# K and Q parts split side by side, with casts on ScalarE, stores on SyncE and reads in 4 KB runs

## The chip, the cores and the metric

The kernel runs on one core of one Trainium2 chip. Times are microseconds of device time for one execution. The engines are PE (TensorE), DVE (VectorE), ACT (ScalarE), POOL (GpSimd) and SP (SyncE). SP and ACT also issue DMAs, shown as SPq and ACTq. A stretch of the trace is given in microseconds from the start of the span.

## The reference, cut to what matters

Two layers follow one another on 8 sequences of 512 tokens with 128 channels, each with a residual. Layer 0 is a gated delta-rule recurrence and a mixture of experts. Layer 1 is an attention whose heads come from a reshape that mixes tokens and channels, and a nested attention whose output weights are cut to the first 128, 64, 32 and 16 channels for four quarters of the tokens. The change touches only how Q and K of layer 1 get to their scores:

```
Q = (X @ Wq + bq).reshape(N, 16, L, 8);  K = (X @ Wk + bk).reshape(N, 16, L, 8)
scores = einsum('neax,nebx->neab', Q * scale, K * scale);  A = softmax(scores, axis=2)
Out = einsum('neab,neax->neax', A, V)
```

V enters by the sum of each row of A alone, so only the scores need Q and K.

## The kernel before

One batch (one sequence of 512 tokens) is worked after another, channels on partitions and tokens along them. The order of the work is written out by hand for each engine; semaphores (`Signal`) join them, and while a batch is in layer 1, pieces of the next batch's layer 0 (gates, convolutions, decays, first inverses) are placed between its instructions. There is no planner.

The fp32 scores are made of bf16 products. Q and K are each written as a sum of three bf16 parts, largest first, and six products of parts are added by the contraction: six groups of rows on the partitions, the part for each group given by `Q_PARTS = (0, 0, 1, 0, 1, 2)` and `K_PARTS = (0, 1, 0, 2, 1, 0)`. Because a head mixes tokens and channels, the parts must change their layout, and that is done through DRAM.

In the attention of a batch this goes as follows. PE projects K, Q and V (line 926) and then runs 24 warming matmul passes (`keep_warm`, line 556). VectorE adds the bias and scales K (`project`, line 1668), casts it to the first part (1656), subtracts that part (1658), casts the rest (1660), subtracts (1662) and casts again (1664). Then it does the same for Q. Each instruction waits for the one before it. `attn_spread(sp, b, 1)` on SP stores K's parts as they come (line 347, six stores of 128 KB, since a part that serves several groups is stored several times) and then reads them back (line 353) in three DMAs of 256 KB: 16 partitions, one run of 16 KB each. `attn_spread(sc, b, 0)` does the same for Q on ACT. After K's read SP stores the next batch's gates (`gate_stores`, line 399 on). POOL copies K head by head into a layout for the weight load (line 1879, first two heads for the first pair of scores), and PE's scores (line 943) wait for the reads of Q and for POOL. VectorE takes the minimum of each pair (1684), ACT exponentiates (1261).

The nested attention has the same pattern: `project` on VectorE, `nested_spread(sc, b, 1)` for K on ACT and `nested_spread(sp, b, 0)` for Q on SP. Three stores of 128 KB a side (line 362) are followed by six reads of 128 KB (line 367: 16 partitions, one run of 8 KB each). PE projects (977, 982), runs 20 warming passes, and starts the nested scores (996) when all twelve reads have landed.

## Time and profile before

| | us |
|---|---|
| median of 3 runs (3360.6 to 3378.8) | 3367.95 |
| the profiled execution, its own time | 3361.72 |
| span of the profiled execution | 3359.9 |
| PE busy | 2739.7 (82%) |
| DVE busy | 1874.9 (56%) |
| ACT busy | 1387.7 (41%) |
| POOL busy | 646.9 (19%) |

The mean granted TensorE clock is 0.895 of full speed. A busy share is an average over stages with different limits; the chain of waits follows the work back from the last instruction, at each step to what released it, and so tells where time is set. "Landing" of a DMA is the time from its issue to its completion. Eight batches repeat one pattern, about 400 us each; where one of them is shown, it is the third. The last batch has no next one to prepare.

### The profile page before, as it was taken

What the parts mean: (1) busy time and instruction counts of PE and PEld (TensorE: products, weight loads), DVE (VectorE), ACT (ScalarE), POOL (GpSimd) and SP (SyncE); (2) the same over time, 40 slices, a digit from 0 to 9 for tenths busy, and PEclk for the clock granted to TensorE, in tenths of its full rate; (3) what the DMA queues carried; (4) which work ended last, traced back from release to release, by engine and by line L of the source; (5) the groups of instructions that cost most, each with busy time, mean ns of one, the idle gap of its engine ahead of it and who ended that gap; (6) DMA issues with size and microseconds to landing.
All of it is one profiled execution on the core that took longest, in us unless ns stands there. A gap on an engine that the chain in (4) does not pass through costs nothing.

```text
span 3359.9 us, 91252 instructions
## 1 busy us (share of the span) xinstructions
PE 2739.7 (82%) x39796; PEld 1438.0 (43%) x39796; DVE 1874.9 (56%) x3509; ACT 1387.7 (41%) x3035; POOL 646.9 (19%) x700
## 2 busy tenths in 40 slices
PE   3488888897878978788887879888788897887977
PEld 1375225642266413664236532375224742256412
DVE  4445675465653766537655466545575465654355
ACT  1243444435334363343633436344354434444252
POOL 0131121221121211312113121131122211112210
PEclk8699889998899988999879988799888998899987
DMA  3201222012320123203131122211222012320111
GB/s 102 62 15 48 46 64 49 14 48 48 66 48 11 48 49 73 47 4 82 39 76 22 49 42 58 50 22 49 46 58 54 14 48 47 64 46 12 62 27 32
DMA packets 224670, 154.72 MB, mean 46 GB/s; under 512 B 179208, under 2 KB 206088, under 8 KB 216592
## 3 DMA queue, kind: packets, MB, share of 16 engines
q1 hardware_dynamic: 210832, 126.85, 16.0%
q10 hardware_dynamic: 13440, 22.03, 3.9%
q8 instruction: 314, 5.14, 0.6%
q14 instruction: 84, 0.69, 0.1%
HBM read 107.85 MB, written 41.21 MB: 44 GB/s over the span
## 4 chain that ended last, share of the span: by engine, by line
PE 64%; DVE 18%; DMA 7%; issue 6%; ACT 3%; SPq 1%; ACTq 1%; DVEq 0%; POOL 0%
PE bank L955 7%; PE bank L664 5%; PE bank L1017 4%; PE bank L943 4%; PE bank L556 4%; PE bank L892 4%; PE bank L683 3%; PE bank L883 3%; PE bank L884 3%; PE bank L620 3%; DMA heads_scratch<-arenaB 3%; PE bank L996 3%; PE bank L1031 2%; PE bank L679 2%; PE bank L650 2%
## 5 line engine op out<-in xcount | busy, mean ns | idle before, releaser
L1261 ACT ACTIVATE arenaB<-bank,arenaB 128x512 f32<-128x512 f32 x512 | 346.9, 685 | 234.2 <-DVE arenaB L1684 227.9
L1684 DVE TENSOR_REDUCE arenaB<-bank 128x2 f32<-128x1024 f32 x256 | 311.5, 1222 | 227.2 <-PE bank L943 227.2
L1464 DVE TENSOR_TENSOR arenaB<-bank,W 128x256 f32<-128x256 f32 x384 | 159.7, 423 | 339.9 <-PE bank L664 334.3
L664 PE MATMUL bank<-arenaB 64*64 64x64 f32 x6144 | 249.3, 234 | 68.5 <-DVE arenaA L1508 51.3
L1409 DVE SCALAR_TENSOR_TENSOR arenaA<-bank,W,arenaA 128x511 f32<-128x511 f32 (+2 forms) x384 | 286.5, 748 | 22.8 <-ACT arenaA L1102 4.7
L955 PE MATMUL bank<-arenaB 128*1 128x512 f32 x1024 | 274.1, 629 | 22.3 <-DVE arenaB L1689 22.3
L683 PE MATMUL bank<-arenaB 64*64 64x64 f32 x6144 | 251.5, 235 | 30.8 <-DVE arenaB L1464 16.6
L556 PE MATMUL bank<-W 128*128 128x512 f32 x548 | 275.2, 642 | 0.0
L943 PE MATMUL bank<-arenaA,arenaB 48*128 48x512 bf16 x512 | 172.7, 428 | 122.0 <-DMA arenaA<-heads_scratch 113.1
L1874 POOL TENSOR_TENSOR arenaB<-arenaB,arenaA 128x512 f32<-128x512 f32 x120 | 152.1, 1273 | 618.2 <-DMA arenaA<-comb_scratch 377.3
L664 PEld LDWEIGHTS bank<-arenaB 64*64 64x64 f32 x6144 | 222.6, 147 | 92.8 <-DVE arenaA L1508 59.0
L1115 ACT ACTIVATE arenaB<-bank 128x256 f32<-128x256 f32 x384 | 147.0, 385 | 269.4 <-PE bank L683 220.1
L683 PEld LDWEIGHTS bank<-arenaB 64*64 64x64 f32 x6144 | 222.9, 146 | 40.1 <-DVE arenaB L1464 24.6
L1760 DVE TENSOR_REDUCE mq<-bank 128x1 f32<-128x512 f32 x256 | 166.8, 688 | 111.2 <-PE bank L996 103.2
L1282 ACT ACTIVATE arenaB<-bank 128x512 f32<-128x512 f32 x256 | 143.0, 594 | 118.8 <-PE bank L1031 118.6
L1239 ACT ACTIVATE arenaB<-bank,W 128x512 f32<-128x512 f32 x136 | 93.5, 687 | 236.0 <-PE bank L884 235.9
L1120 ACT ACTIVATE arenaB<-bank 128x256 f32<-128x256 f32 x384 | 133.0, 384 | 129.9 <-PE bank L683 125.6
L943 PEld LDWEIGHTS bank<-arenaA,arenaB 48*128 48x128 bf16 x512 | 31.8, 99 | 356.9 <-issue 183.3
L1843 POOL TENSOR_TENSOR arenaB<-arenaB,glB 128x512 f32<-128x512 f32 x56 | 58.4, 1043 | 636.4 <-DVE arenaB L1503 571.8
L996 PE MATMUL bank<-arenaA 96*128 96x512 bf16 x256 | 145.1, 591 | 38.6 <-issue 20.6
L679 PE MATMUL bank<-arenaB 64*64 64x64 f32 x4096 | 169.5, 238 | 5.9 <-issue 4.0
L1803 POOL TENSOR_TENSOR arenaB<-W,tc 128x512 f32<-128x512 f32 x64 | 66.0, 1053 | 510.8 <-DVE x L1787 281.6
(230 smaller groups left out, 5129.2 us busy)
## 6 DMA issues: line engine op xcount, KB each, us to landing
arenaA<-comb_scratch SPq DMA_DIRECT2D x24, 1280.0 KB, 9.1
l_scratch<-arenaB SPq DMA_DIRECT2D x32, 512.0 KB, 2.7
arenaB<-gamma_scratch SPq DMA_DIRECT2D x16, 640.0 KB, 7.9
arenaB<-eg_scratch SPq DMA_DIRECT2D x32, 256.0 KB, 9.8
A<-l_scratch SPq DMA_DIRECT2D x512, 4.0 KB, 1.8
arenaB<-x_scratch SPq DMA_DIRECT2D x512, 4.0 KB
arenaA<-eg_scratch SPq DMA_DIRECT2D x16, 512.0 KB, 7.5
arenaB<-gamma_scratch SPq DMA_DIRECT2D x16, 384.0 KB, 5.7
```

The lines of the kernel that those rows point to most:

```text
L556: pe.matmul(ps[bank][:, :], w("ident"), w("wqkv", 0, 512), start=True, stop=True)
L664: mm = pe.matmul(cell(bank, res_half(e, g), q), L[c][s, q, :], T[s, q, :], start=True, stop=True)
L679: pe.matmul(cell(TB if c else ZB, tok_half(e, g), q), Zk, Wm[s, q, :], start=True, stop=True)
L683: mm = pe.matmul(cell(ZB if c else TB, res_half(e, g), q), Wm[s, q, :], Zk, start=True, stop=True)
L943: mm = pe.matmul(ps[PAIR_BANK[p % 3] + i % 2][:, :], KXe[u][0:48, 512 * (i % 4) + 128 * k:512 * (i % 4) + 128 * k + 128], QX[0:48, :, 32 * ...
L955: mm = pe.matmul(ps[4 + p // 8 % 2][32 * j:32 * j + 1, :], zrec[:, i % 8:i % 8 + 1], Ering[i % 8], start=(p % 8 < 2), stop=(p % 8 >= 6))
L996: pe.matmul(ps[2 + i % 2][:, :], QH[0:96, h, 128 * q:128 * q + 128], KH[0:96, h, :], start=True, stop=True).then_inc(b_s.sem, 1)
L1261: ex = sc.activation(Ering[i % 8], ps[PAIR_BANK[p % 3] + t][:, :], ACT.Exp, bias=mcol[:, i % 8:i % 8 + 1], scale=-1.0, accum_out=zcol[:, i ...
L1409: ve.scalar_tensor_tensor(conv_out(t)[:, sh:S], conv_bank(t)[:, 0:S - sh], w("convw", KSZ * ORDER[t] + j, KSZ * ORDER[t] + j + 1), conv_ou ...
L1464: ve.tensor_tensor(Wm[:, 4 * g:4 * g + 4, :], group(bank, g).rearrange("a (q t) -> a q t", q=4), mask, ALU.mult).then_inc(w_ev.sem, 1)
L1684: ve.tensor_reduce(mcol[:, 2 * (p % 4):2 * (p % 4) + 2], both(bank), AX, ALU.min).then_inc(a_m.sem, 1)
L1760: ve.tensor_reduce(mq[:, i:i + 1], ps[2 + i % 2][:, :], AX, ALU.min).then_inc(b_m.sem, 1)
```

## The change

- In `project`, K and Q are worked side by side. VectorE scales K, then Q, then subtracts for K, for Q, for K, for Q. The third part is written in bf16 by the second subtraction. The casts to the first and second parts are done by ACT (`casts`), which signals VectorE and SP. Q's remainder gets a buffer of its own, `r2`.
- All stores are issued by SP (`attn_stores`, `nested_stores`), in the order K, Q of part 0, K, Q of part 1, K, Q of part 2.
- Behind them SP reads Q and ACT reads K (`attn_reads`, `nested_reads`); in the nested attention, too, ACT reads K and SP reads Q, as before.
- Each attention read of 256 KB becomes two of 128 KB, each with two separate runs of 4 KB for each of 16 partitions. The nested reads keep their form.
- Waits on the split count to 6 in place of 12; waits on the attention's reads count to 96 in place of 48.

```diff
-        slot[0] += 4
+        slot[0] = 28
+        r2 = take(1)
...
-        a_mm, a_dve, a_act = Signal("attn_proj_mm", 3), Signal("attn_split", 12), Signal("attn_v", 1)
+        a_mm, a_dve, a_act = Signal("attn_proj_mm", 3), Signal("attn_split", 6), Signal("attn_v", 1)
+        a_cast, b_cast = Signal("attn_cast", 4), Signal("b_cast", 4)
         a_wr = [Signal(f"a_part{i}_stored", 16 * (3 - i % 3)) for i in range(6)]
         b_wr = [Signal(f"b_part{i}_stored", 16) for i in range(6)]
-        a_in = [Signal(f"attn_spread_{l}", 3 * 16) for l in "qk"]
+        a_in = [Signal(f"attn_spread_{l}", 6 * 16) for l in "qk"]
...
-        def attn_spread(eng, b, t):
-
-            parts, order, rows_in, k0 = ((qsp, Q_PARTS, QXrow, 6), (ksp, K_PARTS, KXrow, 0))[t]
+        def attn_stores(sp, b):
+
             for part in range(3):
-                eng.wait_ge(a_dve.sem, a_dve.at(b, k0 + 2 * part + 2))
-                for i in range(6):
-                    if order[i] == part:
-                        eng.dma_start(head_d[t, 128 * i:128 * i + 128, :], parts[part]).then_inc(a_wr[3 * t + part].sem, 16)
+                for t in (1, 0):
+                    if part < 2:
+                        sp.wait_ge(a_cast.sem, a_cast.at(b, 2 * part + 2 - t))
+                    else:
+                        sp.wait_ge(a_dve.sem, a_dve.at(b, 6 - t))
+                    for i in range(6):
+                        if (Q_PARTS, K_PARTS)[t][i] == part:
+                            sp.dma_start(head_d[t, 128 * i:128 * i + 128, :], (qsp, ksp)[t][part]).then_inc(a_wr[3 * t + part].sem, 16)
+
+        def nested_stores(sp, b):
+
+            for part in range(3):
+                for t in (1, 0):
+                    if part < 2:
+                        sp.wait_ge(b_cast.sem, b_cast.at(b, 2 * part + 2 - t))
+                    else:
+                        sp.wait_ge(b_dve.sem, b_dve.at(b, 6 - t))
+                    sp.dma_start(part_d[3 * t + part, :, :], (qsp, ksp)[t][part]).then_inc(b_wr[3 * t + part].sem, 16)
+
+        def attn_reads(eng, b, t):
+
+            order, rows_in = ((Q_PARTS, QXrow), (K_PARTS, KXrow))[t]
             eng.wait_ge(f2_mm.sem, f2_mm.at(b, NE))
             for g in ((0, 1, 2), (0, 2, 1))[t]:
                 for i in (2 * g, 2 * g + 1):
                     stored = a_wr[3 * t + order[i]]
                     eng.wait_ge(stored.sem, stored.at(b, stored.per))
-                eng.dma_start(rows_in[16 * g:16 * g + 16, :],
-                              head_d[t, 256 * g:256 * g + 256, :].rearrange("(x g) t -> x (g t)", g=16)
-                              ).then_inc(a_in[t].sem, 16)
-
-        def nested_spread(eng, b, t):
-
-            parts, order, rows_in, k0 = ((qsp, Q_PARTS, QHrow, 6), (ksp, K_PARTS, KHrow, 0))[t]
-            for part in range(3):
-                eng.wait_ge(b_dve.sem, b_dve.at(b, k0 + 2 * part + 2))
-                eng.dma_start(part_d[3 * t + part, :, :], parts[part]).then_inc(b_wr[3 * t + part].sem, 16)
+                for a in range(2):
+                    eng.dma_start(rows_in[16 * g:16 * g + 16, :].rearrange("x (b a z) -> x b a z", b=2, a=2)[:, :, a, :],
+                                  head_d[t, 256 * g:256 * g + 256, :].rearrange("(x b a g) t -> x b a (g t)", b=2, a=2, g=4)[:, :, a, :]
+                                  ).then_inc(a_in[t].sem, 16)
+
+        def nested_reads(eng, b, t):
+
+            order, rows_in = ((Q_PARTS, QHrow), (K_PARTS, KHrow))[t]
...
-                attn_spread(sp, b, 1)
+                attn_stores(sp, b)
+                attn_reads(sp, b, 0)
...
-                nested_spread(sp, b, 0)
+                nested_stores(sp, b)
+                nested_reads(sp, b, 0)
...
-                pe.wait_ge(a_in[0].sem, a_in[0].at(b, 48))
-                pe.wait_ge(a_dve.sem, a_dve.at(b, 12))
+                pe.wait_ge(a_in[0].sem, a_in[0].at(b, 96))
+                pe.wait_ge(a_dve.sem, a_dve.at(b, 6))
...
+            def casts(b, from_dve, cast):
+                sc.wait_ge(from_dve.sem, from_dve.at(b, 1))
+                sc.activation(ksp[0], ks, ACT.Copy).then_inc(cast.sem, 1)
+                sc.wait_ge(from_dve.sem, from_dve.at(b, 2))
+                sc.activation(qsp[0], qs, ACT.Copy).then_inc(cast.sem, 1)
+                sc.wait_ge(from_dve.sem, from_dve.at(b, 3))
+                sc.activation(ksp[1], r1, ACT.Copy).then_inc(cast.sem, 1)
+                sc.wait_ge(from_dve.sem, from_dve.at(b, 4))
+                sc.activation(qsp[1], r2, ACT.Copy).then_inc(cast.sem, 1)
...
+                casts(b, a_dve, a_cast)
                 sc.wait_ge(a_mm.sem, a_mm.at(b, 3))
                 sc.activation(vT, ps[4][:, :], ACT.Identity, bias=w("bv")).then_inc(a_act.sem, 1)
                 if follow:
                     gate_decay(b + 1)
-                attn_spread(sc, b, 0)
+                attn_reads(sc, b, 1)
...
                 layer_norm(b, 3)
-                nested_spread(sc, b, 1)
+                casts(b, b_dve, b_cast)
+                nested_reads(sc, b, 1)
...
-                def split(sig, k0, src, parts):
-
-                    ve.tensor_copy(parts[0], src).then_inc(sig.sem, 1)
-                    ve.wait_ge(sig.sem, sig.at(b, k0 + 1))
-                    ve.tensor_tensor(r1, src, parts[0], ALU.subtract).then_inc(sig.sem, 1)
-                    ve.wait_ge(sig.sem, sig.at(b, k0 + 2))
-                    ve.tensor_copy(parts[1], r1).then_inc(sig.sem, 1)
-                    ve.wait_ge(sig.sem, sig.at(b, k0 + 3))
-                    ve.tensor_tensor(r1, r1, parts[1], ALU.subtract).then_inc(sig.sem, 1)
-                    ve.wait_ge(sig.sem, sig.at(b, k0 + 4))
-                    ve.tensor_copy(parts[2], r1).then_inc(sig.sem, 1)
-                    ve.wait_ge(sig.sem, sig.at(b, k0 + 5))
-
-                def project(sig_mm, sig, bank, bias, k0, dst, parts, scale):
-                    ve.tensor_scalar(dst, ps[bank][:, :], bias, scale, ALU.add, ALU.mult).then_inc(sig.sem, 1)
-                    ve.wait_ge(sig.sem, sig.at(b, k0 + 1))
-                    split(sig, k0 + 1, dst, parts)
+                def project(ready, done, cast, k_bias, q_bias, k_scale, q_scale):
+
+                    ve.wait_ge(ready.sem, ready.at(b, 1))
+                    ve.tensor_scalar(ks, ps[2][:, :], k_bias, k_scale, ALU.add, ALU.mult).then_inc(done.sem, 1)
+                    ve.wait_ge(ready.sem, ready.at(b, 2))
+                    ve.tensor_scalar(qs, ps[3][:, :], q_bias, q_scale, ALU.add, ALU.mult).then_inc(done.sem, 1)
+                    ve.wait_ge(cast.sem, cast.at(b, 1))
+                    ve.tensor_tensor(r1, ks, ksp[0], ALU.subtract).then_inc(done.sem, 1)
+                    ve.wait_ge(cast.sem, cast.at(b, 2))
+                    ve.tensor_tensor(r2, qs, qsp[0], ALU.subtract).then_inc(done.sem, 1)
+                    ve.wait_ge(cast.sem, cast.at(b, 3))
+                    ve.tensor_tensor(ksp[2], r1, ksp[1], ALU.subtract).then_inc(done.sem, 1)
+                    ve.wait_ge(cast.sem, cast.at(b, 4))
+                    ve.tensor_tensor(qsp[2], r2, qsp[1], ALU.subtract).then_inc(done.sem, 1)
 
                 scale = float(np.float32(1.0 / np.sqrt(128)))
-                ve.wait_ge(a_mm.sem, a_mm.at(b, 1))
-                project(a_mm, a_dve, 2, bqk[:, 1:2], 0, ks, ksp, scale)
-                ve.wait_ge(a_mm.sem, a_mm.at(b, 2))
-                project(a_mm, a_dve, 3, bqk[:, 0:1], 6, qs, qsp, -scale)
+                project(a_mm, a_dve, a_cast, bqk[:, 1:2], bqk[:, 0:1], scale, -scale)
...
-                project(b_mm, b_dve, 2, bqk[:, 3:4], 0, ks, ksp, 1.0)
-                ve.wait_ge(b_mm.sem, b_mm.at(b, 2))
-                project(b_mm, b_dve, 3, bqk[:, 2:3], 6, qs, qsp, -scale)
+                project(b_mm, b_dve, b_cast, bqk[:, 3:4], bqk[:, 2:3], 1.0, -scale)
```

## Rows read from the trace of the kernel before

**Rows 1.** The page's chain that ended last, shares of the span by line.

```profile
PE bank L955 7%; PE bank L664 5%; PE bank L1017 4%; PE bank L943 4%; PE bank L556 4%; PE bank L892 4%; PE bank L683 3%; PE bank L883 3%; PE bank L884 3%; PE bank L620 3%; DMA heads_scratch<-arenaB 3%; PE bank L996 3%; PE bank L1031 2%; PE bank L679 2%; PE bank L650 2%
```

**Rows 2.** Waits of PE, whole run: line, released by: us in total, times, longest.

```profile
PE bank L943 <- DMA arenaA<-heads_scratch: 113.1, 8, 15.3
...
PE bank L996 <- issue: 20.6, 7, 3.7
```

**Rows 3.** The chain, third batch, K/Q split to first scores: start, us, what.

```profile
1183.00 12.87 DMA heads_scratch<-arenaB
...
1195.94 6.50 DMA arenaA<-heads_scratch
...
1202.49 1.05 PE bank L943 x2
```

**Rows 4.** The chain, same stretch of the last batch.

```profile
3184.51 0.76 DVE arenaB L1668
...
3190.26 8.50 DMA heads_scratch<-arenaB
...
3207.30 1.05 PE bank L943 x2
```

**Rows 5.** Timeline, third batch: start, busy us, engine, line, what.

```profile
1175.67 0.74 DVE L1668 TENSOR_SCALAR arenaB<-bank,head_biases 128x512 f32<-128x512 f32 x1
...
1176.91 2.77 SPq L347 DMA_DIRECT2D heads_scratch<-arenaB  x6
...
1176.90 0.69 ACT L1251 ACTIVATE arenaB<-bank,W 128x512 f32<-128x512 f32 x1 [3.51 <-PE bank L926]
...
1177.61 1.28 ACT L1098 ACT_TABLE_LOAD   x1
...
1180.53 2.98 ACTq L347 DMA_DIRECT2D heads_scratch<-arenaB  x6
...
1189.54 4.51 POOL L1879 COPY arenaB<-arenaA 48x512 bf16<-48x512 bf16 x8 [26.01 <-DMA arenaA<-heads_scratch]
...
1189.60 6.65 ACTq L353 DMA_DIRECT2D arenaA<-heads_scratch  x3
```

**Rows 6.** Timeline, third batch, the nested K/Q spread.

```profile
1271.98 3.01 PE L977 MATMUL bank<-xn,W 128*128 128x128 f32 x16 [1.36 <-DVE xn L1734]
...
1277.55 2.81 ACTq L367 DMA_DIRECT2D arenaA<-parts_scratch  x6
...
1278.42 2.69 SPq L362 DMA_DIRECT2D parts_scratch<-arenaB  x3
...
1283.38 3.40 SPq L367 DMA_DIRECT2D arenaA<-parts_scratch  x6
```

**Rows 7.** The chain, third batch, end of the nested spread.

```profile
1277.06 11.47 PE bank L556 x20
...
1288.53 2.84 issue
```

**Rows 8.** Line 353 on ACT, last batch: the three Q reads.

```profile
DMA to landing us min/median/max: 4.5/6.2/7.5
```

**Rows 9.** Line 367 on ACT, third batch: the six nested K reads, landing.

```profile
DMA to landing us min/median/max: 3.4/4.7/5.9
```

**Rows 10.** Line 347 on SP, whole run: landing of the K stores.

```profile
DMA to landing us min/median/max: 1.7/1.8/1.9
```

**Rows 11.** Stage of the weights' load: busy by engine, PEclk, DMA share, GB/s.

```profile
8.00:12.00 4.00, 0.00 (x0) 0.00 (x0) 0.00 (x0) 0.00 (x0) 0.00 (x0) 1.00 1.06 451
```

**Rows 12.** The same columns, the third batch's wait and the scores behind it.

```profile
1190.00:1202.40 12.40, 0.00 (x0) 0.00 (x0) 0.00 (x0) 0.00 (x0) 4.05 (x8) 0.51 0.80 67
```

**Rows 13.** Single lines: ns min/median/max, first and last start.

```profile
L1658 DVE TENSOR_TENSOR arenaB<-arenaB x32: 691/693/694, 372.9 to 3285.8; 128x512 f32<-128x512 f32 x32
...
L1065 ACT ACTIVATE sq<-xc x24: 629/629/630, 295.5 to 3273.3; 128x512 f32<-128x512 f32 x24
```

**Rows 14.** SP's queue, third batch, the first row-sum store.

```profile
1222.77 0.60 SPq L494 DMA_DIRECT2D rowsum_scratch<-arenaB  x1
```

More of the change, by code:

```diff
@@ L328, in build @@
         b_xn = Signal("nested_affine", 2)
-        b_mm, b_dve, b_pool, b_v = Signal("b_proj_mm", 3), Signal("b_split", 12), Signal("b_vpad", 3), Signal("b_v_ready", 4)
+        b_mm, b_dve, b_pool, b_v = Signal("b_proj_mm", 3), Signal("b_split", 6), Signal("b_vpad", 3), Signal("b_v_ready", 4)
         b_dma = Signal("b_spread", 12 * 16)
@@ L988, in _ @@
                 pe.wait_ge(b_dma.sem, b_dma.at(b, 12 * 16))
-                pe.wait_ge(b_dve.sem, b_dve.at(b, 12))
+                pe.wait_ge(b_dve.sem, b_dve.at(b, 6))
                 pe.wait_ge(b_v.sem, b_v.at(b, 4))
@@ L1735, in _ @@
                 scale = float(D) ** -0.5
-                ve.wait_ge(b_mm.sem, b_mm.at(b, 1))
-                project(b_mm, b_dve, 2, bqk[:, 3:4], 0, ks, ksp, 1.0)
-                ve.wait_ge(b_mm.sem, b_mm.at(b, 2))
-                project(b_mm, b_dve, 3, bqk[:, 2:3], 6, qs, qsp, -scale)
+                project(b_mm, b_dve, b_cast, bqk[:, 3:4], bqk[:, 2:3], 1.0, -scale)
                 if follow:
@@ L1874, in _ @@
                     po.tensor_tensor(act[j % 3], hid[j % 3], combB[:, j - 2, :], ALU.mult).then_inc(f_pool.sem, 1)
-                po.wait_ge(a_in[1].sem, a_in[1].at(b, 48))
+                po.wait_ge(a_in[1].sem, a_in[1].at(b, 96))
                 for g in range(H1):
@@ L1897, in _ @@
                 if b < B - 1:
-                    po.wait_ge(b_dve.sem, b_dve.at(b, 12))
+                    po.wait_ge(b_dve.sem, b_dve.at(b, 6))
                     first_chunks(b + 1)
```

## The prediction

> **What bounds the kernel now.** I read the chain of waits first. By line it is spread thin, but one entry is no work at all: the stores of the split parts to DRAM, 3% of the span [rows 1]. The table of PE's waits then puts a size on the stretch: PE stands 113.1 us, once per batch, before its first attention scores (line 943), waiting for Q read back from DRAM. Before the nested scores (line 996) it stands another 20.6 us in seven batches, put down to "issue" because the released semaphore is not named [rows 2]. Those two waits are all that this change can reach.
>
> In the third batch the chain shows the first wait from inside. The last Q store is issued at 1183.00 and lands 12.87 us later. Only then is the last Q read issued (1195.94), which lands after 6.50 us, and the scores start at 1202.49 [rows 3]. A K store on SP lands in 1.8 us [rows 10], so 11 of those 12.87 us are not the store: it stands behind K's reads, which SP issues as soon as K's stores are in, and later behind Q's own first read and the gate stores. The last batch has no next batch's gates to store. There the same store takes 8.50 us, and the stretch from K's tensor_scalar to the scores is 3207.30 - 3184.51 = 22.8 us, against 1202.49 - 1175.67 = 26.8 us in the third [rows 3 to 5]. On the third batch's time axis that is 1198.5.
>
> **The change, part by part.**
>
> *The split.* Now VectorE does one side wholly, then the other; ACT's Q stores can only start at 1180.53, 4.9 us after K's tensor_scalar [rows 5]. After the change the order is K, Q, rest of K, rest of Q and so on, with the four casts on ACT. By rows: two tensor_scalars of 0.74, four subtractions of 0.69 (the last two write bf16, which no row shows; I take the same) and about 0.2 us of hand-overs make 4.4 us, if each cast hides beside the other side's subtraction. The nearest ACT row for a cast is 0.63 us for 128x512 from SBUF [rows 13], so it just hides. The last part is then ready near 1180.1 rather than 1182.9. Below, a cast cannot be cheaper than free, which changes nothing here; above, if ACT had to load a table before the first cast, that is 1.28 us [rows 5] in each of 16 splits, 20 us. I take nothing: the Identity at line 1251 (1176.90) runs as soon as PE releases it, and a load comes only before the exponential behind it [rows 5]. ACT's vT, its exponential and the gate scan on VectorE come some 2 us later on ACT, but the scan stood at the end of the 7 us split anyway, and all of it lies inside PE's wait.
>
> *All stores on SP.* Before, two queues issued six stores each. Now SP issues twelve: 2.77/6 = 0.46 us each [rows 5] is 5.5 us, from 1177.1 (0.74 + 0.63 after the start) to 1182.6. So in the attention SP's issue sets the end, not the split, and the last store is issued only some 0.8 us earlier than now. What is gained is what it stands behind: K's stores and Q's are both nearly out before reads begin. Taking 1.8 us for it [rows 10], all is stored by 1184.4; at most, if it is delayed again as in the last batch, 8.5 us [rows 4], 1190.7. The first reads start near 1182.6 (K on ACT, whose parts 0 and 1 have landed by then; Q on SP, which has finished issuing).
>
> *The reads.* This is the term that decides. Alone, three Q reads of 256 KB issued within 0.9 us land after 4.5, 6.2 and 7.5 us, thus about 2.0 us for each further 256 KB [rows 8]; 128 KB reads in 8 KB runs behave alike (six end 2.4 + 5.9 us after the first issue, about 1 us each beyond the first's 3.4) [rows 9]. That 16 KB and 8 KB runs move at one rate is why I give the cut to 4 KB neither gain nor loss in itself. Its use is finer alternation of the two queues. Twelve DMAs in place of six cost 6 x 0.3 us of issue spread over two queues, beside the data.
> - Bound from above: the six 256 KB reads go one after another: 4.5 + 5 x 2.0 = 14.5 us, end 1197.1.
> - Bound from below: reads into different groups of 16 partitions run side by side. Groups 0 and 2 of both sides, four reads, share a limit and group 1's two hide: 4.5 + 3 x 2.0 = 10.5 us, end 1193.1. That the DMA engines can do far more than 256 KB in 2.0 us is shown by the weights' load, 451 GB/s into all partitions [rows 11].
>
> I take 13.5 us, nearer the serial end, which a row shows directly: 1196.1. One cost is new. K now lands as late as Q, and POOL must copy two heads of it before the first pair of scores: eight copies take 4.51 us [rows 5], two 1.1 us. Scores start at 1197.3, 5.2 us earlier than 1202.5 in seven batches and 1.2 us earlier than 1198.5 in the last: **37.5 us**. The bounds give 4.2 x 7 + 0.2 = 30 us and 8.2 x 7 + 4.2 = 62 us.
>
> The Trainium skill, page "SBUF — State Buffer", section "Door 1: The DMA port swizzle", says that partitions 0 to 15 reach 4 of 16 ports, that 32 to 47 share these, and that two concurrent DMAs on different partitions still gain only some 6% over one. The first half agrees with the slow 16-partition reads here (256 KB per 2.0 us is 131 GB/s, against 451 for the weights); no row here shows the second half. By it the reads take the serial 14.5 us.
>
> *SP's later work.* The gate stores follow Q's reads near 1187, where they now go out about with Q's last store on ACT (its stores end at 1183.5) [rows 5]; they land behind reads in both cases, and the rest of that chain runs some 3 us later. It is hidden: SP has nothing due until the first row-sum store at 1222.77 [rows 14], 1217 after the change. On ACT, K's reads delay nothing, since its next work is the exponentials of the scores.
>
> *The nested spread.* Q's projection ends only at 1271.98 + 3.01 = 1274.99 [rows 6], and Q's tensor_scalar now stands ahead of K's first subtraction on VectorE: the last part is ready at about 1278.7 (2.1 us earlier), K's second part 1.2 us later. Before, K's six reads begin at 1277.55 and Q's at 1283.38; scores start at 1291.4. Serially at 1 us each from 1276.9, twelve reads end at 1276.9 + 3.4 + 11 = 1291.3: nothing gained. With full overlap the bound is PE's warming matmuls, which end at 1288.53, 2.84 us before [rows 7]. I take 1.0 us a batch, **8 us**; bounds 0 and 8 x 2.84 = 23.
>
> **Sum.** 37.5 + 8 = 45.5 us. The profiled execution took 3361.7 us (span 3359.9), so 3316 us. The median of the runs is 6 us above it, the lowest 1 us below; I say 3317.
>
> **Rivals.**
> - *Reads strictly serial.* For it: every row of reads in one queue. Attention 30 us, nested 0 to 4: 3330. Chance 0.22. The Trainium skill's page "DMA: Bandwidth & Descriptors", "Issuing engines are not separate DMA queues", says the same of issuing from two engines; by that rule it is this number.
> - *Full overlap.* For it: 451 GB/s with all partitions. 62 plus 15 to 23 us: 3280. Chance 0.13.
> - *The stall moves, it does not go.* K's reads begin at 1182.6, before Q's last store (issued 1182.2 to 1182.6) has landed. If that store still takes 12.9 us, Q's last two reads go out at 1195.2 and land 4.5 to 6.5 us later, at 1199.7 to 1201.7: gain 1.8 us in seven batches, nothing in the last or the nested: 3350. Against it: it shares SP's queue ahead of Q's reads. Chance 0.10.
> - *Slower.* Two queues in 4 KB runs at once move less than one. The data run at 67 GB/s on average from 1190 to 1202.4, when reads and small stores are mixed [rows 12]. The point from which it decides: 1.57 MB must be in by 1201.3, so within 1201.3 - 1182.6 - 2 = 16.7 us, 94 GB/s. At 85 GB/s scores start at 1204.3: 1.8 x 7 + 5.8 = 18 us lost, and 2 us in each nested spread, 16: 3396. Chance 0.10.
>
> My forecast has 0.45. **Range:** 3274 to 3356, from full overlap to the moved stall, and out of it the slower case and a little more. I can tell faster or slower from no change beyond 0.5%, 17 us. Faster: forecast, serial, full overlap and little of the moved stall, 0.81. Within: most of the moved stall, 0.09. Slower: 0.10.
>
> PE's clock gives nothing back in the sum. It falls to half after 1190 with PE idle [rows 12], and an idle of 10 us is still long enough.
>
> **What would show it.** The 113.1 us before line 943 fall to some 75 and change their name to POOL's copy, if K lands last. SP shows twelve stores in about 5.5 us and landings near 2 us for all of them. The reads' landings tell the bounds apart: the last one 14 us after the first issue is serial, 10 is overlap. The 20.6 us before line 996 fall by a third. Wrong would be: stores that still land in 8 us or more, a table load ahead of the casts, or scores later than 1202.5 - 1175.7 = 26.8 us behind K's tensor_scalar.

## The result, and the profile after

The changed kernel takes 3335.4 us (median of 4 runs, 3330.9 to 3343.6), the kernel before 3367.9 (4 runs, 3360.6 to 3378.8): a ratio of 0.9905, with a 95% interval of 0.9876 to 0.9933. It is faster by 32.5 us where 51 were forecast from that median. The profiled execution took 3343.6 us and is 18.1 us shorter than the profiled one of before; it happens to be the slowest of its four.

The page of the kernel after: span, PE's row, and the chain of waits by engine and by line.

```profile
span 3341.8 us, 91251 instructions
...
PE 2744.1 (82%) x39796; PEld 1438.6 (43%) x39796; DVE 1828.4 (55%) x3413; ACT 1426.8 (43%) x3099; POOL 648.7 (19%) x700
...
PE 65%; DVE 17%; DMA 6%; issue 6%; ACT 3%; SPq 3%; ACTq 1%; POOL 0%; DVEq 0%
PE bank L974 7%; PE bank L683 5%; PE bank L1036 4%; PE bank L962 4%; PE bank L911 4%; PE bank L575 3%; PE bank L702 3%; PE bank L902 3%; PE bank L903 3%; PE bank L639 3%; DMA arenaA<-heads_scratch 3%; PE bank L1015 3%; PE bank L1050 2%; PE bank L698 2%; PE bank L669 2%
```

The entry to look at is the DMA. Before it was `heads_scratch<-arenaB`, the stores [rows 1]; now it is `arenaA<-heads_scratch`, the reads, with the same 3%. The lines moved by 19: the first attention scores are now line 962, the nested ones line 1015.

Waits of PE, kernel after: line, released by, us in total, times, longest.

```profile
PE bank L962 <- DMA arenaA<-heads_scratch: 80.7, 7, 15.3
...
PE bank L962 <- POOL arenaB L1901: 10.0, 1, 10.0
...
PE bank L1015 <- issue: 16.0, 7, 4.0
...
PE bank L1015 <- DMA arenaA<-parts_scratch: 3.0, 1, 3.0
```

Line 962 waits 90.7 us in its eight batches, against 113.1 [rows 2]: 22.4 us gone. Line 1015 waits 19.0, against 24.1 (20.6 of it in [rows 2], 3.5 in the batch that has a DMA's name).

The chain, third batch, kernel after: start, us, what.

```profile
1183.39 0.05 issue
1183.50 0.61 SPq L373
...
1186.69 16.31 DMA arenaA<-heads_scratch
1203.00 0.05 issue
1203.05 1.04 PE bank L962 x2
```

Before, a store of 12.87 us was followed by a read of 6.50 [rows 3]. The wait for the store has gone: SP goes from its last store straight to the six reads. But the last read now takes 16.31 us. In the fourth batch it takes 11.16:

```profile
1592.75 11.16 DMA arenaA<-heads_scratch
1603.91 0.05 issue
1603.95 1.06 PE bank L962 x2
```

The timeline of the third batch, kernel after, shows the order of work (start, busy us, engine, line, what).

```profile
1176.24 0.74 DVE L1688 TENSOR_SCALAR arenaB<-bank,head_biases 128x512 f32<-128x512 f32 x1
...
1177.02 0.63 ACT L1121 ACTIVATE arenaB<-arenaB 128x512 bf16<-128x512 f32 x1 [3.06 <-DVE arenaB L1688]
...
1177.67 5.72 SPq L352 DMA_DIRECT2D heads_scratch<-arenaB  x12
...
1179.73 0.69 DVE L1698 TENSOR_TENSOR arenaB<-arenaB 128x512 bf16<-128x512 f32 x1
...
1180.29 1.28 ACT L1117 ACT_TABLE_LOAD   x1
...
1182.91 4.05 ACTq L373 DMA_DIRECT2D arenaA<-heads_scratch  x6
...
1183.50 3.78 SPq L373 DMA_DIRECT2D arenaA<-heads_scratch  x6
...
1187.95 0.43 SPq L417 DMA_DIRECT2D gl_scratch<-u  x1
...
1197.29 4.50 POOL L1901 COPY arenaB<-arenaA 48x512 bf16<-48x512 bf16 x8 [33.19 <-DMA arenaA<-heads_scratch]
1203.05 2.74 PE L962 MATMUL bank<-arenaA,arenaB 48*128 48x512 bf16 x6 [15.31 <-DMA arenaA<-heads_scratch]
```

K is in and POOL copies it from 1197.29, one head in 0.56 us. In six batches the scores start 0.75 to 0.77 us behind the copy's start, and by then Q's last read has only just landed: in the fourth batch at 1603.91, with the scores at 1603.95. The waits of PE above name the read in seven batches and POOL in one. Here the scores start at 1203.05. The next two stretches are of that wait (busy us of PE, PEld, DVE, ACT, POOL, then PE's clock, DMA share, GB/s):

```profile
1198.24:1200.24 2.00, 0.00 (x0) 0.00 (x0) 0.00 (x0) 0.00 (x0) 2.00 (x5) 0.50 0.00 0
1200.24:1202.24 2.00, 0.00 (x0) 0.00 (x0) 0.00 (x0) 0.00 (x0) 1.55 (x3) 0.50 0.00 0
```

No DMA engine has any work, and still the last read has not reported. Something other than the amount of data holds it back.

From here on I measure each kernel by one pair of numbers read from its timelines: the time from K's tensor_scalar (VectorE, attention) to the first attention scores, and the same for the nested spread.

```
to the attention scores, batches 1 to 8                              mean   nested
before  25.19  26.23  26.82  25.92  26.14  26.22  26.30  22.79     25.70    18.31
after   21.80  21.74  26.81  21.64  26.12  21.52  21.82  21.68     22.89    18.14
```

The attention gives 8 x 2.81 = 22.5 us and the nested spread 8 x 0.17 = 1.4. From the attention scores to the nested tensor_scalar a batch takes 73.5 us in place of 72.9, which costs 4.7. Together that is 19.2 us, and the two profiled executions differ by 18.1. The other 14 us of the medians' 32.5 are not in this profile; other executions of the same kernel lie up to 13 us below it.

### The profile page after: what moved, and what is told of

Its sections match the earlier page's. It is cut to its first block, busy times and chain, and to the rows that moved or that the text cites. A ratio compares the mean times of both kernels' runs of the same rounds, so it can differ in the third digit from the quotient of the medians.

```text
span 3341.8 us, 91251 instructions
## 1 busy us (share of the span) xinstructions
PE 2744.1 (82%) x39796; PEld 1438.6 (43%) x39796; DVE 1828.4 (55%) x3413; ACT 1426.8 (43%) x3099; POOL 648.7 (19%) x700
## 4 chain that ended last, share of the span: by engine, by line
PE 65%; DVE 17%; DMA 6%; issue 6%; ACT 3%; SPq 3%; ACTq 1%; POOL 0%; DVEq 0%
PE bank L974 7%; PE bank L683 5%; PE bank L1036 4%; PE bank L962 4%; PE bank L911 4%; PE bank L575 3%; PE bank L702 3%; PE bank L902 3%; PE bank L903 3%; PE bank L639 3%; DMA arenaA<-heads_scratch 3%; PE bank L1015 3%; PE bank L1050 2%; PE bank L698 2%; PE bank L669 2%
## 5 line engine op out<-in xcount | busy, mean ns | idle before, releaser
L683 PE MATMUL bank<-arenaB 64*64 64x64 f32 x6144 | 246.6, 232 | 69.9 <-DVE arenaA L1539 51.1
L1440 DVE SCALAR_TENSOR_TENSOR arenaA<-bank,W,arenaA 128x511 f32<-128x511 f32 (+2 forms) x384 | 286.3, 747 | 22.9 <-ACT arenaA L1131 4.8
L974 PE MATMUL bank<-arenaB 128*1 128x512 f32 x1024 | 274.3, 630 | 22.3 <-DVE arenaB L1714 22.3
L702 PE MATMUL bank<-arenaB 64*64 64x64 f32 x6144 | 247.9, 232 | 33.4 <-issue 17.2
L683 PEld LDWEIGHTS bank<-arenaB 64*64 64x64 f32 x6144 | 219.9, 146 | 94.4 <-DVE arenaA L1539 58.9
L702 PEld LDWEIGHTS bank<-arenaB 64*64 64x64 f32 x6144 | 218.7, 144 | 43.5 <-DVE arenaB L1495 22.4
L698 PE MATMUL bank<-arenaB 64*64 64x64 f32 x4096 | 168.1, 235 | 8.1 <-issue 6.3
## 6 DMA issues: line engine op xcount, KB each, us to landing
arenaB<-eg_scratch SPq DMA_DIRECT2D x32, 256.0 KB, 10.4
```

Of the source, the lines that this page charges most:

```text
L683: mm = pe.matmul(cell(bank, res_half(e, g), q), L[c][s, q, :], T[s, q, :], start=True, stop=True)
L698: pe.matmul(cell(TB if c else ZB, tok_half(e, g), q), Zk, Wm[s, q, :], start=True, stop=True)
L702: mm = pe.matmul(cell(ZB if c else TB, res_half(e, g), q), Wm[s, q, :], Zk, start=True, stop=True)
L974: mm = pe.matmul(ps[4 + p // 8 % 2][32 * j:32 * j + 1, :], zrec[:, i % 8:i % 8 + 1], Ering[i % 8], start=(p % 8 < 2), stop=(p % 8 >= 6))
L1440: ve.scalar_tensor_tensor(conv_out(t)[:, sh:S], conv_bank(t)[:, 0:S - sh], w("convw", KSZ * ORDER[t] + j, KSZ * ORDER[t] + j + 1), conv_ou ...
```

## Experiments

The first theory: what is left in batches 3 and 5 comes from the next batch's gate stores, which SP issues right behind Q's reads; the last batch, without them, was 3.3 us shorter than the mean of the others already before [rows 4]. The rivals: the reads themselves set the time (16 partitions a group, 4 KB runs, two queues), or the split does. Each ratio is against runs of the kernel before on the same chip; E1 to E4 share one chip, E5, E6, E7 and E9 another, E11 to E14 a third, and the changed kernel's 0.9905 comes from a chip of its own.

**E1. After, gate stores behind the reads' landing.**

```diff
                 attn_reads(sp, b, 0)
                 if follow:
+                    sp.wait_ge(a_in[0].sem, a_in[0].at(b, a_in[0].per))
+                    sp.wait_ge(a_in[1].sem, a_in[1].at(b, a_in[1].per))
                     gate_stores(b + 1)
```

> The changed kernel with one edit: SP issues the next batch's gate stores only when all reads of Q and K have landed. Theory A (the small gate stores, issued right behind Q's reads, keep the completion of Q's last read back in some batches: in the changed kernel scores start 26.8 and 26.1 us behind K's tensor_scalar in two of eight batches, 21.5 to 21.8 us in the other six): all eight batches start their scores at 21.5 to 22 us and the released-by-DMA wait before the scores falls by about 10 us; time about 5 to 10 us below the changed kernel. Rival B (the late landings are due to the reads themselves, whose bytes take as long as before): one or two batches still start at 26 us. Rival C (the gate chain on SP becomes late by waiting): the row-sum stores or the decays wait, and the time rises.

3315.3 us, ratio 0.9887 (0.9843 to 0.9932). Scores at +21.80 on average, none later than +22.66. PE's wait falls to 70.8 us in seven batches.

**E2. Before, with the same two waits behind `attn_spread(sp, b, 1)`.**

> The kernel before with the same one edit: gate stores only when Q's and K's reads have landed. Theory A (most of the change's gain is that Q's last store no longer stands in company with the gate stores): scores start near 22.8 us behind K's tensor_scalar in all batches, as they do in the last batch before, where there are no gate stores, in place of 25.2 to 26.8; gain 7 x 3.3 = 23 us, so that about 1 us per batch, 9 us in all, is left between this kernel and the changed one. Rival B (the gain comes from the stores' and reads' order itself): under 8 us gained, scores still at 25 us or later.

3327.7 us, ratio 0.9922 (0.9899 to 0.9945), scores at +21.95. Nothing of the change is in this kernel, and yet it has most of its gain. Q's last store takes 7.47 us in place of 12.87 [rows 3] in the third batch.

**E3. After, reads in three 16 KB-run DMAs a side**, with the old destination rows.

> The changed kernel with the attention's reads as three DMAs a side of one 16 KB run per partition again, in place of six with 4 KB runs. Theory (both queues' reads share one limit of about 120 GB/s whatever the run): K and Q still all land 20.5 to 21 us behind K's tensor_scalar, time within 5 us of the changed kernel. Rival (the short runs are what lets the two queues alternate, and a long run holds up completion of others): reads end 2 to 4 us later, 16 to 30 us slower; or, since six DMAs less are issued on each queue, up to 1 us a batch earlier, 8 us faster.

3325.7 us, 0.9911 (0.9884 to 0.9938), scores at +22.90; without the one late batch (the seventh, +25.21) at +22.3 to +22.9, where the changed kernel's undisturbed ones stand at +21.5 to +21.8. POOL's copy of K starts at +20.8 and +20.9 in the two, so K comes in at the same rate. The finer cut lets Q end some 0.9 us earlier, 7 us in all or 0.2%, which the times can't tell. Where the 0.9 us come from stands in the chain of the third batch:

```profile
1180.74 5.42 DMA heads_scratch<-arenaB
...
1186.22 10.30 DMA arenaA<-heads_scratch
```

With K's reads in 16 KB runs beside it, Q's last store takes 5.42 us, where all of the changed kernel's stores land within 1.9, and Q's last read goes out behind it. K's reads begin at +6.7 in both, so it takes the short runs as well as the order of the stores to let this store land at once.

**E4. After, with the old split:** casts on VectorE, K wholly and then Q, SP storing K's six and then Q's six.

```diff
-            for part in range(3):
-                for t in (1, 0):
+            for t in (1, 0):
+                for part in range(3):
-                casts(b, a_dve, a_cast)
```

> The changed kernel with the split undone: VectorE casts itself and does K wholly, then Q, as in the kernel before; the stores stay on SP (K's six, then Q's six), the reads as changed. Theory A (SP's issue of twelve stores at 0.45 us sets the end, not the split): in the attention Q's last store is issued at most 1 us later and K's reads start earlier, so scores start within 1 us of the changed kernel's 21.7 us; the whole within 8 us. Rival B (the split is what gives the gain): scores 2.9 us later in each of eight batches and 2 us in the nested spread, 23 to 40 us slower.

3315.4 us, 0.9886 (0.9846 to 0.9927), scores at +21.00. K is in 6 us earlier: POOL copies it from +14.6 in place of +20.9. Undoing the split loses nothing. Without the two late batches the scores start at +20.6, where the changed kernel's six undisturbed ones average +21.7. The new split has the better end (Q's last part is ready earlier) but the worse beginning: it shares VectorE between K and Q, so the first read goes out 6.7 us behind K's tensor_scalar, and here after 5.0. From the first issue to the last landing it is about 15 us either way (14.9 and 15.5 on average), so the earlier beginning is what counts.

**E5. After, all reads on SP, K's first.**

> The changed kernel with all of the attention's reads issued by SP, K's six first and then Q's six, none by ACT. Theory (the reads share one limit and follow one another; two queues give nothing): K lands after about half of the time, near 15 us behind K's tensor_scalar, Q at the same 20.9 us as K does in the changed kernel, so POOL's copy is hidden and scores start at 20.5 to 21.5 us, 0 to 1 us a batch earlier; but Q's first read waits for twelve issues of 0.6 us, up to 1 us the other way. Time within 8 us of the changed kernel. Rival (two queues overlap): the last read lands 2 us or more later, 16 us slower or more.

3330.2 us, 0.9944 (0.9922 to 0.9966), scores at +23.36, seven batches at 22.8 to 23.1 and one at 26.2. SP issues twelve reads in 7.60 us. Against +21.5 to +21.8, the second queue is worth about 1.2 us in an undisturbed batch. Neither expectation held in full: K is in only at +16.7, and the last read lands 1.2 us later, not earlier and not by 2. Half of that is the start (SP's first read goes out at +7.3, ACT's at +6.7), the other half is in the reads themselves (15.6 us in place of 15.0), and no run shows why.

**E6. Before, with the new split and casts only.**

> The kernel before with the split side by side and the casts on ACT alone; K's stores and reads stay on SP, Q's on ACT, in 16 KB runs. Theory A (the split by itself is worth little, since the last Q store waits for K's reads in the DMA engines anyway): scores start at 24 to 26.5 us behind K's tensor_scalar, time within 10 us of the kernel before. Rival B (Q's parts, 2.9 us earlier, get in ahead of K's reads): scores 3 us earlier in each batch, 20 us or more faster.

3369.6 us, 1.0059 (1.0031 to 1.0087): slower, by 21 us where at most 10 were expected. The attention gains 1.3 us (+24.38), the nested spread loses 2.8 (+21.09). Its timeline, third batch, shows why:

```profile
1278.51 0.63 ACT L1110 ACTIVATE arenaB<-arenaB 128x512 bf16<-128x512 f32 x1 [6.12 <-DVE arenaB L1677]
...
1281.76 2.43 SPq L370 DMA_DIRECT2D parts_scratch<-arenaB  x3
...
1282.49 0.63 ACT L1116 ACTIVATE arenaB<-arenaB 128x512 bf16<-128x512 f32 x1 [0.16 <-DVE arenaB L1683]
1282.50 1.33 ACTq L370 DMA_DIRECT2D parts_scratch<-arenaB  x3
...
1284.28 2.70 ACTq L375 DMA_DIRECT2D arenaA<-parts_scratch  x6
```

ACT both casts and stores K here, in program order, so K's first store waits for the last of the four casts, though its part was ready at 1279.14. The split needs the move of the stores to SP; without that it is a loss.

**E11 and E12** (one run each, beside one of the kernel before, 3350.7 us) divide the gate stores. The two large ones are 32 KB each, the third is `gl_scratch`: 128 rows of one f32, 4 bytes each. E11 moves the small one alone behind the reads, E12 the two large ones alone.

```diff
-                sp.dma_start(gl_d.rearrange("h c q -> (h c q)").unsqueeze(1), gm[:, C - 1:C]).then_inc(gl_st.sem, 16)
                 sp.dma_start(eg_d.rearrange("h c q t -> (h c q) t"), EG).then_inc(eg_st.sem, 16)
+                if b > 0:
+                    sp.wait_ge(a_in[0].sem, a_in[0].at(b - 1, a_in[0].per))
+                    sp.wait_ge(a_in[1].sem, a_in[1].at(b - 1, a_in[1].per))
+                sp.dma_start(gl_d.rearrange("h c q -> (h c q)").unsqueeze(1), gm[:, C - 1:C]).then_inc(gl_st.sem, 16)
```

That is E11; in E12 the same two waits stand behind the small store and ahead of the two large ones.

> The kernel before, with only the store of the last gammas (128 elements of 4 bytes) moved behind the landing of Q's and K's reads; the two 32 KB gate stores stay where they are. If that store of single elements is what keeps Q's last store back: scores start 22 us behind K's tensor_scalar in the first seven batches, in place of 25.2 to 26.8, as with all three stores late. If the 32 KB stores (256-byte rows) do it: still 25 to 26.8 us. If both share it: near 24.

3331.7 us, scores at +21.54 to +22.21 in the first seven batches and +22.80 in the last. The chain, third batch (start, us, what):

```profile
1174.85 7.62 DMA heads_scratch<-arenaB
...
1182.54 7.15 DMA arenaA<-heads_scratch
1189.69 0.05 issue
1189.73 0.60 PE bank L946
```

> The complement: the store of the last gammas (128 elements of 4 bytes) stays early, the two 32 KB gate stores go behind the landing of the reads. If the single elements are to blame: scores at 25 to 26.8 us behind K's tensor_scalar; if the 32 KB stores are: 22 us.

3350.9 us, as the kernel before; scores at +24.8 to +25.6 in the first seven.

```profile
1182.01 10.41 DMA heads_scratch<-arenaB
...
1192.50 7.75 DMA arenaA<-heads_scratch
1200.24 0.05 issue
1200.29 1.04 PE bank L946 x2
```

Beside this 512-byte store Q's last store is 2.8 us and Q's last read 0.6 us longer. The mean of the first seven batches gives the whole account: no gate store beside the reads +21.9 (E2), the two large ones +22.0 (E11), the small one +25.3 (E12), all three +26.1 (before). So the small one alone costs 3.5 us a batch, and 64 KB in rows of 256 bytes 0.1 us. The 0.8 us between E12 and the kernel before can be the large stores beside the small one, or the loads of the gates that SP issues next: the two waits hold these back too, in E2, E11 and E12 alike, and no run tells the two apart. Part of the 12.87 us of [rows 3] has its cause here; the 7.6 us that stay are the wait behind K's reads.

The small store is slow by itself. In E2, where SP issues the three only when all reads are in, their landings are, in this order, those of `gamma_by_half` (32 KB), `gl_scratch` (512 bytes) and `eg_scratch` (32 KB):

```profile
L399 SPq DMA_DIRECT2D gamma_by_half<-u x8: 330/338/338, 58.4 to 2794.7; - x8
DMA to landing us min/median/max: 1.5/1.5/3.4
L400 SPq DMA_DIRECT2D gl_scratch<-u x8: 426/430/436, 58.7 to 2795.1; - x8
DMA to landing us min/median/max: 7.3/7.5/8.1
L402 SPq DMA_DIRECT2D eg_scratch<-u x8: 320/422/432, 59.2 to 2795.6; - x8
DMA to landing us min/median/max: 7.2/7.7/8.6
```

The 32 KB store ahead of the small one lands in 1.5 us, the equal one behind it in 7.7. In E12, where the small one has long landed before they go out, both take 1.5 to 1.6 (median); only the first pair of that run, issued right behind a small store, takes 8.0 and 8.9. So what is issued right behind the 4-byte rows lands with them.

**E13 and E14. After, all reads behind all stores, in two orders of the groups** (one run each): both sides' first two groups are issued, the third only when these have landed. E13 starts with groups 0 and 2, for which the prediction supposed a shared limit; E14 with groups 0 and 1.

```diff
+            for w_ in a_wr:
+                eng.wait_ge(w_.sem, w_.at(b, w_.per))
-            for g in ((0, 1, 2), (0, 2, 1))[t]:
+            for g in (0, 2, 1):                      # E14: (0, 1, 2)
+                if g == 1:                           # E14: 2
+                    for l in range(2):
+                        eng.wait_ge(a_in[l].sem, a_in[l].at(b, 64))
```

> The changed kernel with all reads started only when all stores have landed, first groups 0 and 2 of both sides (partitions 0 to 15 and 32 to 47, 1 MB), and group 1 only when these have landed. Serial: the last of the eight first DMAs lands about 10 us after the first issue. If groups 0 and 2 share a limit that group 1 does not, the same 10 us here, and only the next kernel is quicker.

> The same with groups 0 and 1 first (partitions 0 to 15 and 16 to 31), and group 2 only behind them. If reads into different groups run side by side (the bound of 10.5 us for all reads in the prediction): the eight first DMAs land within 6.5 to 8 us of the first issue, 2 to 4 us sooner than with groups 0 and 2. If all reads are strictly serial: the same 10 us.

In the third batch of E13 SP's first read is issued at 1195.24 and the fifth, behind the landing of eight reads, at 1206.89: 11.65 us for 1 MB. In E14 it is 1189.00 and 1200.52: 11.5 us. Over the eight batches it is 11.6 to 11.8 us and 11.2 to 11.6. The pair of groups makes a difference of 0.3 us on average, not of 2 to 4. As kernels both are slow (3375.8 and 3365.0 us), from their added waits.

**E7. After, `keep_warm(12)` to `keep_warm(22)`.** A side question: PE's clock is at half when the scores start [rows 12], and stays there for another 8 to 17 us. I held PE busy through the wait.

> The changed kernel with 44 in place of 24 warming matmul passes before the attention's scores, so that PE is busy until about 20 us behind K's tensor_scalar instead of 11.5. Theory (the idle before the scores costs a second time: the granted clock is at 0.50 when they start and comes back 8 to 17 us later, and a pair of scores with its row sums takes 2.77 us in place of 1.49): the clock stays at 1.00, scores to the nested tensor_scalar falls from 71 to 75 us to about 68, time 30 to 45 us below the changed kernel. Rival (the clock falls anyway, or later, with more work done): under 10 us gained.

3323.3 us, 0.9921 (0.9892 to 0.9949), no gain that this can tell from E3 or from the changed kernel's 0.9905. Stretches of the third batch, columns as above:

```profile
1187.00:1192.12 5.12, 1.46 (x5) 0.39 (x3) 0.00 (x0) 0.00 (x0) 2.85 (x6) 1.00 0.40 43
1192.12:1197.00 4.88, 2.94 (x10) 0.70 (x12) 3.97 (x5) 2.98 (x9) 1.65 (x3) 0.66 0.04 5
1197.00:1208.00 11.00, 11.00 (x40) 1.23 (x36) 7.96 (x13) 9.09 (x27) 2.28 (x4) 0.84 0.12 21
1208.00:1212.00 4.00, 3.84 (x16) 0.51 (x14) 3.61 (x6) 3.87 (x11) 0.00 (x0) 1.00 0.25 63
```

The scores start at 1192.12 with full clock, after PE has been idle for 3.66 us, but within 2 us it falls to half all the same (0.66 on average over the stretch) and comes back at about 1200. This is one of the two late batches; in the others PE idles 0.8 to 1.8 us before the scores, and the clock still falls 0.8 to 3.9 us behind their start. E9 shows the same in all of its eight batches. What is won is some 1 us a batch, not the 4 to 5 that I had worked out.

**E9. E4 with the two waits of E1 and `keep_warm(21)`.**

> Three edits on the changed kernel: the split as before on VectorE (K wholly, then Q), gate stores after all reads have landed, 42 warming passes. Expected if the parts add: scores 20.4 us behind K's tensor_scalar in every batch with the clock at 1.00; about 3275 us where the kernel before takes 3356 (ratio 0.975). If the warming passes outlast the reads or the clock falls anyway: no better than the old split alone, ratio 0.989.

3304.0 us (3302.9 to 3309.1), 0.9857 (0.982 to 0.9893): the best kernel here, though less than expected, and 0.5% ahead of the changed kernel's ratio, with intervals that overlap. The scores start at +20.4 to +20.9 in every batch, 1.2 us earlier on average than in E1, which has the new split. In its chain, third batch, store and read are both short, 6.39 and 5.10 us.

## Why the prediction was right, and where it was not

The sign, the place and the range held; the gain was 32.5 us for 51 forecast (18.1 for 45.5 between the profiled executions). By its steps:

- **Split: right.** Forecast 4.4 us, measured 1179.73 + 0.69 - 1176.24 = 4.2. Each cast takes 0.63 us and hides beside a subtraction of 0.69. The table load comes behind them (1180.29), as forecast. The subtraction that writes bf16 takes 0.69 as well. What I did not ask is whether the split is worth anything: E4 says no, and E6 that alone it costs 0.6%.
- **Stores: right.** Twelve in 5.72 us (0.48 each, forecast 0.46), all landing within 1.7 to 1.9 us, against 1.8 forecast.
- **Reads: mis-sized, with the wrong reason.** From the first issue (1182.91, +6.67) to K landed (+21.05) are 14.4 us, and to Q's last read 15.0 in an undisturbed batch; I took 13.5 for all of them, the serial bound was 14.5. The overlap by partition groups that gave the lower bound does not exist, as E13 and E14 show: 1 MB takes 11.65 and 11.5 us whatever the groups. 1 MB in 11.6 us is 90 GB/s with the latency of first issue and last landing in it. The Trainium skill's page "SBUF — State Buffer", section "Can I just issue two DMAs to hit both halves?", has two concurrent DMAs, one at partition 0 and one at 64, gain only 6% over one. These runs, on other partitions, agree. By the section before it, "Door 1: The DMA port swizzle", partitions 32 to 47 share the ports of 0 to 15 and 16 to 31 do not, and that too makes next to no difference here.
- **POOL's copy of two heads: the wrong wait, and a hit by luck.** I let K land as late as Q and the copy follow with 1.1 us of its own. K lands 0.6 to 0.8 us ahead of Q's last read, one head (0.56 us) is enough, and so nearly all of the copy is hidden: the wait of PE keeps the name of the read in seven batches and has POOL's in one. The start of the undisturbed batches, +21.5 to +21.8, is where I had it, +21.6, since 1.5 us too few for the reads and 1.1 us for a copy that is hidden almost cancel, and the reads begin 0.3 us earlier than I had them.
- **Attention sum: the step that failed is "SP's later work".** I let the gate stores follow Q's reads at no cost: "they land behind reads in both cases". Only their own consumers were looked at, not what they do to the reads beside them. In batches 3 and 5 the scores come 5.2 and 4.5 us late, which is 9.7 us over the eight; E1 takes it back. They are most of why the wait before the scores fell to 90.7 us and not to some 75. I had this in hand, since the last batch was 4 us shorter already [rows 4], and used it as a base for that batch only.
- **The rest of the attention gap is in the base.** The forecast took 5.2 us a batch from the third batch alone, whose stretch of 26.8 is the longest of the eight. The first seven average 26.12. At +21.6 each, the eight would have given 7 x 4.5 + 1.2 = 32.8 us, not 37.5; with the two late batches off, 23.1, beside 22.5 measured.
- **Nested spread: mis-sized.** Forecast 8 us, measured 1.4, near the lower bound of 0, which was that of serial reads. K's reads start behind ACT's four casts, 4.70 us after K's tensor_scalar (1282.72 - 1278.02), where before they started after 3.99 [rows 6]; the last read is issued 1.7 us earlier. From the first read's issue to the last landing it is 12.0 to 14.7 us in the eight batches, where the serial sum had 14.4. The third batch is the quickest of them, and there PE's own matmuls end only 0.37 us before the scores, where they ended 2.84 before [rows 7].

Of the rivals, the serial reads (3330 us) describe the reads best: by them all are in at +21.4, measured +21.3 to +21.8 in the six good batches. The Trainium skill's page "DMA: Bandwidth & Descriptors", "Issuing engines are not separate DMA queues", has DMAs issued by several engines run on the same DMA engines, so that a second issuing engine saves only the time of issuing. E5 agrees in the main: all reads on one queue cost 1.2 us in an undisturbed batch, half of it from the later first issue. The moved stall came true in another form: it moved from Q's store to Q's read, in two batches of eight. The slower case did not: from 1185 to 1198 the reads ran at 114 GB/s on average, and 94 were needed.

So the change is faster because Q's last store no longer goes out beside the 4-byte rows of the next batch's gates, and this can be had in the old kernel by moving one store (E11). That the store no longer stands behind K's reads is worth next to nothing by itself. The pair to compare is E1 and E2, the new and the old kernel with the gate stores out of the way: scores at +21.80 and +21.95, the nested ones at +18.12 and +18.38, 0.9887 and 0.9922 with intervals that overlap. The bytes of the reads take their time either way, and what was a wait for the store becomes a wait for the last read. The split is no part of the gain: in the undisturbed batches it costs 1.1 to 1.2 us (E4 against the changed kernel, E9 against E1). The shorter runs are worth 0.9 us a batch at most.

**What stays open.** That the small store delays the reports of other transfers is shown by E2 and E11 against E12, and by the 32 KB store behind it. How it does so is not: the DMA engines have no work in the last 4 us of the wait. In batches 3 and 5 of the changed kernel Q's last read reports 0.3 and 1.4 us before the small store does, in the other batches that have one 4.9 to 6.1 us before it. Why only these two are caught I can't say; E4, E5 and E7 too have late ones just there (E4's by 1.4 and 2.1 us, E7's by 2.1 and 3.7, E5 only in the third, by 3.2), and E3 one in the seventh.

## What to carry to other kernels

When a wait is due to a DMA that takes far longer than its bytes explain, look at what else is issued within the same microseconds, and move the smallest-grained transfer first: one of 4 bytes a row cost more than 64 KB in rows of 256 bytes. Its own landing time, 7.5 us with the reads out of the way where a 32 KB store takes 1.5, would have named it. Where reads follow one another, the first read's start and the bytes set the end, so get the first part out early rather than the last part. Price a transfer that only "goes out later" by what it does to its neighbours, not by its own consumer. And take the base of a per-batch gain from all batches, not from the one that the chain happened to show.

## What the runs showed of the hardware

- A store of 128 rows of 4 bytes took 7.3 to 8.1 us to land with no read beside it (E2), and a 32 KB store issued right behind it 7.2 to 8.6, where the equal one ahead of it took 1.5 (median). Beside the split's stores and reads it made Q's last store 10.4 us long in place of 7.6 (E12 against E11).
- Which two groups of 16 partitions 1 MB of reads goes into makes next to no difference: 11.65 and 11.5 us (third batch). With 4 KB and with 16 KB runs K is in equally late, at +20.9 and +20.8, but the last 128 KB store, issued together with the first of these reads, took 5.4 us beside 16 KB runs (E3) and 1.8 beside 4 KB runs (changed kernel, both third batch). Issued 2.7 us behind the first read it took 6.4 us beside 4 KB runs too (E9).
- A read can report some 4 us after the last byte moved on any of the core's DMA engines (changed kernel, third batch: DMA share 0.00 from 1198.24 to 1202.24, scores released at 1203.00).
- The matmul clock was 1.00 when the scores started in seven of E7's batches and all of E9's, with PE idle 0.7 to 3.7 us before. It fell to half 0.8 to 4.2 us later, while PE was working on the scores (2.94 of 4.88 us busy in E7's third batch), and came back 7.7 to 19 us behind their start.
